# A second copy of the routed rows made later, one expert tile fewer, and an adapter that loads its rows ahead of its weights

## What was changed

The normalisation of a group is cut in two: the first copy where both were, the second behind the scatter of the group before. A new semaphore, `copied`, counts the second copies; what overwrites the mean and deviation, and the scatter, wait for it. The number of expert tiles goes from 136 to 135. In the adapter the weights' loads are issued after the first two groups of rows, and the wait for them moves from the start of TensorE and VectorE to TensorE's first matmul with a weight.

```diff
--- before.py
+++ after.py
@@ -457,9 +457,11 @@
                     if (g + -1).exists:
                         rt.deviation(pool, g + -1)
                     if (g + -1).exists and g.n < NG:
-                        rt.normalise(pool, nc.gpsimd, g + -1)
+                        rt.normalise(pool, nc.gpsimd, g + -1, 0)
                     if (g + -2).exists:
                         rt.scatter(pool, g + -2)
+                    if (g + -1).exists and g.n < NG:
+                        rt.normalise(pool, nc.gpsimd, g + -1, 1)
                 else:
                     if later:
                         emptied(pool, g2, "QP")
@@ -739,7 +741,8 @@
                     if u % 4 == 3 and g1.exists:
                         shift_parts(g1, u // 4)
                     if first and (g.n, u) == (NG, 4):
-                        rt.normalise(dve, nc.vector, g + -1)
+                        for k in range(TOP):
+                            rt.normalise(dve, nc.vector, g + -1, k)
                 if first and g.n == -2:
                     split_first_group(g + 2)
             run_steps(dve, step, LAST_STEP)
@@ -925,7 +928,7 @@
 TOP = 2
 REGION = TOKENS + S
 ROW = D + 4
-TILES = (TOKENS * TOP // S + E) // 2 * 2
+TILES = TOKENS * TOP // S + E - 1
 TILE_COLUMNS = (TILES + S - 1) // S
 SPARE = E * REGION
 ROUTED_ROWS = SPARE + E * S
@@ -970,9 +973,9 @@
         self.slot_f = sb("slot_f", [S, GB, TOP])
         self.slot = two(lambda p: sb(f"slot{p}", [S, GB, TOP], mybir.dt.uint32))
         (self.stats_ready, self.aggregated, self.eps_added, self.rstd_ready, self.normed, self.shifted, self.exp_ready,
-         self.gap_ready, self.e2_ready, self.hits_ready, self.slot_ready, self.order) = (sem("R_" + n) for n in (
+         self.gap_ready, self.e2_ready, self.hits_ready, self.slot_ready, self.order, self.copied) = (sem("R_" + n) for n in (
              "stats_ready", "aggregated", "eps_added", "rstd_ready", "normed", "shifted", "exp_ready", "gap_ready",
-             "e2_ready", "hits_ready", "slot_ready", "order"))
+             "e2_ready", "hits_ready", "slot_ready", "order", "copied"))
         self.scattered = two(lambda p: sem(f"R_scattered{p}"))
 
 
@@ -995,20 +998,19 @@
                 self.nc.vector.bn_stats(self.stats[:, b], self.out_t[g.par][:, b]).then_inc(self.stats_ready, 1)
         else:
             wait_apart(dve, self.stats_ready, (g.n + 1) * GB, self.passed)
-            wait(dve, self.normed, g.n)
+            wait(dve, self.copied, g.n)
             for b in range(GB):
                 last = self.nc.vector.bn_aggr(self.mv[:, b], self.stats[:, b])
             last.then_inc(self.aggregated, 1)
 
-    def normalise(self, eng, vec, g):
+    def normalise(self, eng, vec, g, k):
         eng.wait_ge(self.rstd_ready, g.n + 1)
 
         wait(eng, self.scattered[g.par], g.pair * GB * TOP * 16)
-        for k in range(TOP):
-            for b in range(GB):
-                last = vec.tensor_scalar(self.xn[g.par][:, k, b, 0:D], self.out_t[g.par][:, b], self.mv[:, b, 0:1],
-                                         self.rstd[:, b:b + 1], ALU.subtract, ALU.mult)
-        last.then_inc(self.normed, 1)
+        for b in range(GB):
+            last = vec.tensor_scalar(self.xn[g.par][:, k, b, 0:D], self.out_t[g.par][:, b], self.mv[:, b, 0:1],
+                                     self.rstd[:, b:b + 1], ALU.subtract, ALU.mult)
+        last.then_inc(self.copied if k else self.normed, 1)
 
     def form_products(self, dve, g, part):
 
@@ -1168,6 +1170,7 @@
 
 
     def deviation(self, pool, g):
+        wait(pool, self.copied, g.n)
         wait_apart(pool, self.aggregated, g.n + 1, self.passed)
         self.nc.gpsimd.tensor_scalar(self.rstd[:], self.mv[:, :, 1], EPS, None, ALU.add).then_inc(self.eps_added, 1)
         wait_apart(pool, self.eps_added, g.n + 1, self.passed)
@@ -1175,6 +1178,7 @@
 
     def scatter(self, pool, g):
         wait_apart(pool, self.slot_ready, g.n + 1, self.passed)
+        pool.wait_ge(self.copied, g.n + 1)
         for b in range(GB):
             for k in range(TOP):
                 self.nc.gpsimd.indirect_dma_start(
@@ -1313,7 +1317,7 @@
                     pool.dma_start(ys[ts * S:(ts + 1) * S], y_t[ts % NY][:]).then_inc(y_stored[ts % NY], 16)
             run(step)
             for i in range(NY):
-                pool.wait_ge(y_stored[i], TILES // NY * 16)
+                pool.wait_ge(y_stored[i], len(range(i, TILES, NY)) * 16)
 
         @block.tensor
         def _(pe):
@@ -1462,16 +1466,20 @@
 
         @block.sync
         def _(sp):
-            sp.dma_start(w1T[:], W1_t).then_inc(loaded, 16)
-            sp.dma_start(w2T[:], W2_t).then_inc(loaded, 16)
-            sp.dma_start(wgT[:], wg_t).then_inc(loaded, 16)
-            sp.dma_start(bg_bc[:], bg.unsqueeze(0).to_broadcast([S, E])).then_inc(loaded, 16)
+            def load_weights():
+
+                sp.dma_start(wgT[:], wg_t).then_inc(loaded, 16)
+                sp.dma_start(bg_bc[:], bg.unsqueeze(0).to_broadcast([S, E])).then_inc(loaded, 16)
+                sp.dma_start(w1T[:], W1_t).then_inc(loaded, 16)
+                sp.dma_start(w2T[:], W2_t).then_inc(loaded, 16)
 
             def step(g):
                 g3, gm = g + 3, g + -1
                 if g3.exists:
                     wait_apart(sp, normed, g3.n - 1, passed)
                     sp.dma_start(x_t[g3.par][:], x_v[g3.n]).then_inc(x_loaded[g3.par], 16)
+                if isinstance(g.pair, int) and g.n == -2:
+                    load_weights()
                 if g.exists:
                     wait_apart(sp, summed, (g.n - 1) * GB, passed)
                     sp.dma_start(res_t[g.par][:], x_v[g.n]).then_inc(res_loaded[g.par], 16)
@@ -1511,7 +1519,6 @@
 
         @block.tensor
         def _(pe):
-            pe.wait_ge(loaded, 16 * 4)
             pe.wait_ge(made, 1)
             def step(g):
                 g1 = g + 1
@@ -1523,6 +1530,8 @@
                             last = nc.tensor.transpose(ps_x[:, j], xn[:, j], ident[:])
                         last.then_inc(x_turned, 1)
                     if b == 1 and g1.exists:
+                        if isinstance(g1.pair, int) and g1.n == 0:
+                            pe.wait_ge(loaded, 16 * 4)
                         pe.wait_ge(xT_ready, g1.n + 1)
                         wait(pe, gap_ready, g1.n)
                         for j in range(GB):
@@ -1575,7 +1584,6 @@
         @block.vector
         def _(dve):
             v_ = nc.vector
-            dve.wait_ge(loaded, 16 * 4)
             dve.wait_ge(made, 2)
 
             def step(g):
```

## The computation

```python
# B=64 batches, S=128 rows, D=128; side (64,128,128), ctx (64,120,128)
x = x + xattn0(layernorm(x), side, ctx, ctx)       # 16 heads of 8, keys: 128 side + 120 ctx
x = x + ffn0(layernorm(x))                         # routed experts, below
x = x + xattn1(layernorm(x), ctx, ctx)             # 16 heads of 8, 120 keys
x = x + adapter(layernorm(x))                      # 8 small experts, below

def ffn0(h):                                       # E=8, F=352, TOP_K=2
    q, k, v = split(h @ wqkv.T, 3)
    attn = softmax(q[..., :, None] * k[..., None, :])
    logits = einsum('bsej,bsj->bse', attn, v)
    top_logits, idx = top_k(logits, 2)
    scores = softmax(top_logits)
    # for each of the two chosen experts e of a row:
    #   a, g = split(h @ w1[e].T, 2);  out += score * ((silu(a) * g) @ w2[e].T)

def adapter(h):                                    # E=8, R=64, K=2, scaling 2
    gates, idx = top_k(h @ Wg.T + bg, 2)           # gates: softmax over the two
    eout = 2 * einsum('enr,edr->ned', gelu(einsum('nd,erd->enr', h, W1)), W2)
    # out: gate-weighted sum of the two chosen experts
```

## Baseline

| | |
|---|---|
| median of 3 runs | 1742.53 us (1737.79 to 1749.4) |
| profiled execution | 1745.07 us, span 1743.4 us |
| granted TensorE clock, mean | 0.888 |
| PE busy | 1422.3 us (82%) |
| DVE busy | 1109.9 us (64%) |
| POOL busy | 981.8 us (56%) |
| ACT busy | 880.2 us (50%) |
| stretch 787 to 1075 us (expert tiles) | PE busy 285.56 of 288 us |
| stretch 120 to 660 us (first layer, full steps) | PE busy 465.65 of 540 us |

### One profiled run, no edit

The page is one execution under the profiler, slowest core; times in us unless marked ns, Lnnn a source line. Parts: engine busy times, 40 slices in busy tenths (PEclk is TensorE's granted clock), DMA queues, the critical chain, the costliest instruction groups (busy, mean ns, idle before and its releaser), DMA issues. The chain is left out here.

```text
span 1743.4 us, 46619 instructions
## 1 busy us (share of the span) xinstructions
PE 1422.3 (82%) x16824; PEld 1153.7 (66%) x16824; DVE 1109.9 (64%) x3398; ACT 880.2 (50%) x1636; POOL 981.8 (56%) x1124
## 2 busy tenths in 40 slices
PE   2698888888888888829999996178888879859999
PEld 0376666666666676519999996056666667737777
DVE  6687666666666666345655554266677767637776
ACT  1365555555555555516666663035555555534444
POOL 4456666666666664344544444888888875212221
PEclk9799888888888898859999998569998999979999
DMA  6586555555555542132222222577877876412221
GB/s 182 165 238 193 156 174 167 173 169 168 164 170 169 167 153 66 48 133 61 65 66 64 66 64 54 113 197 213 222 202 184 226 189 192 146 49 66 68 72 62
DMA packets 197991, 239.46 MB, mean 137 GB/s; under 512 B 39312, under 2 KB 165264, under 8 KB 190608
## 3 DMA queue, kind: packets, MB, share of 16 engines
q1 hardware_dynamic: 164752, 209.58, 39.6%
q0 software_dynamic: 26880, 25.98, 7.1%
q10 hardware_dynamic: 6144, 1.06, 0.4%
HBM read 148.41 MB, written 87.06 MB: 135 GB/s over the span
## 5 line engine op out<-in xcount | busy, mean ns | idle before, releaser
L671 DVE TENSOR_REDUCE L_neg_max<-L_ps_mx 128x2 f32<-128x496 f32 (+1 forms) x768 | 495.7, 661 | 260.7 <-PE L_ps_mx L818 185.7
L550 ACT ACTIVATE L_p<-L_ps_sc 120x512 f32<-120x512 f32 (+1 forms) x768 | 423.7, 598 | 313.5 <-PE L_ps_sc L805 282.9
L818 PE MATMUL L_ps_mx<-stack_k,stack_q 118*128 118x248 bf16 (+1 forms) x2048 | 318.0, 262 | 99.6 <-DMA stack_q<-L_q_rows 64.2
L805 PE MATMUL L_ps_sc<-stack_q,stack_k 122*120 122x128 bf16 (+1 forms) x3072 | 317.6, 231 | 8.1 <-DMA stack_q<-L_mT 7.5
L805 PEld LDWEIGHTS L_ps_sc<-stack_q,stack_k 122*120 122x120 bf16 (+1 forms) x3072 | 258.6, 130 | 77.3 <-issue 41.8
L838 PE MATMUL L_ps_o<-L_p,L_v 120*9 120x128 f32 (+1 forms) x6144 | 253.8, 296 | 13.4 <-issue 9.9
L818 PEld LDWEIGHTS L_ps_mx<-stack_k,stack_q 118*128 118x128 bf16 x2048 | 155.3, 104 | 155.8 <-DMA stack_q<-L_q_rows 69.3
L412 POOL DMA_INDIRECT L_x<-routed_out,route_slots_all x128 | 200.2, 1564 | 53.0 <-issue 32.5
L838 PEld LDWEIGHTS L_ps_o<-L_p,L_v 120*9 120x9 f32 (+1 forms) x6144 | 154.4, 95 | 71.1 <-issue 48.6
L1402 DVE TENSOR_TENSOR M_hT<-M_act_a,M_ps_g 128x384 f32<-128x384 f32 x136 | 75.4, 555 | 127.8 <-ACT M_act_a L1362 121.1
L1310 POOL COPY M_w<-stack_q 128x384 f32 x136 | 69.6, 512 | 145.1 <-PE M_ps_y L1343 139.6
(11 more groups left out here) (193 smaller groups left out, 2426.2 us busy)
## 6 DMA issues: line engine op xcount, KB each, us to landing
L_q_rows<-L_q_parts_sb SPq DMA_DIRECT2D x192, 192.0 KB
stack_q<-L_q_rows SPq DMA_DIRECT2D x192, 192.0 KB
stack_k<-L_k_rows SPq DMA_DIRECT2D x96, 372.0 KB
stack_k<-L_k_rows SPq DMA_DIRECT2D x96, 180.0 KB
L_k_rows<-L_k_parts_sb SPq DMA_DIRECT2D x32, 372.0 KB
M_x<-routed_in SPq DMA_DIRECT2D x136, 66.0 KB, 1.8
routed_out<-M_y POOLq DMA_DIRECT2D x136, 64.0 KB
x<-L_out SPq DMA_DIRECT2D x32, 256.0 KB, 5.0
```

The costliest lines, as they stand in the source:

```text
L550: nc.scalar.activation(p_t[t][u % 2][:, quarter * 4 * S:(quarter + 1) * 4 * S], ps_sc[n % NSC][0:KEYS[t], :], ACT.Exp).then_inc(sc_read, 1)
L671: nc.vector.tensor_reduce(neg_max[:, b, kk * HPB:(kk + 1) * HPB], v, AX.X, ALU.max, negate=True).then_inc(max_read, 1)
L805: last = mm(ps_sc[n % NSC][0:KEYS[t], j * S:(j + 1) * S], k_st[p][:, b // 2, h, b % 2, k0:k0 + KEYS[t]], q_st[p][:, b // 2, h, b % 2], sta ...
L818: last = mm(ps_mx[i % NMX][:, j * NK:(j + 1) * NK], q_st[p][0:TERM_TOP, b // 2, h, b % 2], k_st[p][0:TERM_TOP, b // 2, h, b % 2], start=Tr ...
```

## On the chip

Faster: a run takes 1.5% less time than it did.

| | before | after |
|---|---|---|
| median of 10 runs | 1743.35 us (1737.79 to 1752.1) | 1718.31 us (1711.77 to 1726.61) |
| ratio | | 0.9849, 95% interval 0.9823 to 0.9874 |
| profiled span | 1743.4 us | 1713.6 us |
| PE busy | 1422.3 us | 1391.9 us |
| granted TensorE clock, mean | 0.888 | 0.902 |

The change wins 25.0 us, about half of the 52 us that the terms of the forecast add up to; 1718.3 us lies above its range, 1668 to 1708 us.

What follows compares the result with a forecast made beforehand. The prediction took TensorE to be held once per first-layer step, waiting for rows GpSimd normalises, and to bound the expert stage. Sum: 1742.5 - 40 (wait) - 8 (clock) - 2 (tile) - 2 (adapter) = 1690 us, range 1668 to 1708.

Steps and rivals of the forecast that it cites:

- the terms of the forecast: Savings forecast over the kernel: wait 40 us, clock 8 us, expert tile 2 us, adapter 2 us.
- The wait: First layer: TensorE's transposes no longer wait for rows GpSimd normalises; all of about 40 us in 14 waits counted.
- So what they disturb there stays: First layer: scatters start 3.1 us earlier, still beside the same matrix work, so their disturbance stays the same.
- The clock: First layer: clock is 0.57 over four microseconds after a wait; a third of 24 us counted won, 8 us.
- The tile and the adapter: Expert stage: one tile of 136 fewer saves 2.1 us; adapter: rows issued ahead of weights save about 2 us.
- the 48 forecast for it: First layer's forecast gain: 40 us from the wait and 8 us from the clock.
- The forecast's path to a slower kernel: First layer: second copies behind waiting scatters delay splits and stack loads, 2 us a step, about 1766 us; slower: chance 0.01.

## Review

### Why the prediction was only half right

**The main cause.** Forecast were 1690 us (1668 to 1708), measured 1718.3. The change took TensorE's wait for the normalised rows away, and GpSimd's indirect scatters of rows to the experts' regions, which run right behind it, took more than half of that back. While GpSimd issues a group's eight scatters (10 us), hardly any result of TensorE is taken up: in the step looked at in the trace after, VectorE and ScalarE both idled 7.2 us before they took up matmuls shown as finished. With the scatters left out of both kernels the change is worth 66.7 us (1649.9 to 1583.2 us); with them 25.0 us (1743.4 to 1718.3 us). A step falls by 4.2 us without scatters (37.6 to 33.4) and by 1.4 us with them (43.5 to 42.1).

**The wait: right in the mechanism.** TensorE's transposes of the routed rows need only the first of the two copies, so making the second later was forecast to remove their wait, 40.0 us in 14 steps. It fell to 2.3 us.

**"So what they disturb there stays": this step failed.** The forecast kept the scatters' price constant and therefore counted the whole wait as won. The price was 5.9 us a step before the change and 8.7 us after it (each kernel against itself without scatters). TensorE's idle time moved: ahead of the matmuls whose row maxima VectorE takes it was 18.3 us in the first layer before, 61.1 us after. With the scatters put back behind the second copy, 3.1 us later, the kernel took 1724.1 us, so it was not their new place in time.

**The clock: the wrong sign where it counted.** The forecast added 8 us because an idle wait is followed by a clock of 0.57. That row (134 to 138 us) stands in the one step that has nothing to scatter: the first scatter of the kernel before starts at 170.9 us. Without scatters the clock in the first layer did rise, from 0.95 to 1.00. With them it fell elsewhere. Before the change TensorE had idled 3 us when the scatters began, and the low clock (0.59 on average in the scatters' ten microseconds, between 0.5, which is 1.2 GHz, and 1, which is 2.4 GHz) fell into a time in which little could be done anyway (72 matmuls in it before, 66 after). After it TensorE enters them at 1.00 (mean 0.85), idles inside them, and the low clock comes behind, where TensorE has matmuls to do: 0.62 instead of 0.78 over eight microseconds, or 8 x 0.16 = 1.3 us a step at full speed. That is of the size of the 2.9 - 1.4 = 1.5 us that a step fails to keep of the wait. With the scatters behind the second copy the two means are 0.91 and 0.58, with indirect scatters to consecutive rows 0.86 and 0.61: the same order, in kernels as slow as the changed one. This link was read from the traces; no run isolated it, so why the scatters' price rose by 2.8 us is argued, not shown.

**The tile and the adapter: right.** Forecast 2 us each; the traces show 1.4 and 1.6 us.

**The sum.** The first layer gave 21.7 us of the 48 forecast for it. The forecast's path to a slower kernel, second copies that are held behind waiting scatters and delay GpSimd's splits, did not arise: the scatters follow each other 0.30 us apart, and GpSimd still idles 7 to 10 us before most steps' first split.

**Whose hold it is.** Plain transfers of the same 128-row blocks from GpSimd, with the same packets and bytes on the same software queue, gave 1579.9 us, as fast as no transfers at all (1583.2). Indirect scatters to the very rows that the plain transfers wrote gave 1722.5 us. So neither the traffic nor the targets' spread in memory holds TensorE back, but the indirect form of these scatters. Indirect gathers, which GpSimd issues in the second attention layer of the same kernel, show no such hold: VectorE took up a result 0.05 us behind the matmuls in the middle of one. The Trainium skill, "DMA: Bandwidth & Descriptors", section "SWDGE vs HWDGE vs iDMA", counts transfers issued from GpSimd, direct and indirect, to one software path; the queue's line in the profiles agrees, 26848 packets for both. By these runs that path alone does not hold TensorE. What in the indirect scatter does it stays open, and so does whether the results themselves are late, or the signals of them, or the start of their readers.

### What to carry to other kernels

A wait taken off the path is worth what the next stretch lets through: look at what runs right behind it, and do not take a disturbance's price as constant when the work ahead of it moves. If the trace before holds one step without the suspect (here the first, with nothing to scatter), compare it ahead of forecasting; it showed 37.2 against 43.5 us. Two engines that start in the same instant behind finished matmuls are a hint that TensorE's modelled ends may not be its real ones.

### What was not expected of the hardware

Eight indirect scatters of 128 rows cost the first layer 5.9 to 8.7 us a step. Over the program that is 1718.3 us with them against 1579.9 with plain transfers of the same bytes, which cost nothing measurable (1583.2 us with none). Indirect gathers of 128 rows show no such hold. GpSimd was busy about 0.96 us with each indirect scatter, 10 us for eight; eight plain transfers took it 4.37 us.
